# A graph network on one core: the edges' attributes as nine split rows, weights in a new order, one copy for the high part, and four dense layers split

## Chip, cores and metric

One NeuronCore of one Trainium2 chip runs the whole kernel. The metric is the device time of one execution in microseconds (us), the median of three runs. TensorE, VectorE, ScalarE, GpSimd and SyncE are PE, DVE, ACT, POOL and SP in the rows; PEld is TensorE's loading of weights.

## What is computed

Two networks on the same graph of 50000 nodes with 128 features and 12500 edges, each followed by a sum with its input and a layer norm. The first has five Chebyshev layers (widths 128, 256, 256, 256, 256, 128), the second three GIN layers with two attributes per edge:

```
def cheb(h, W, b):                      # dinv from the nodes' in-degrees
    agg = segment_sum((h * dinv)[src], dst)
    return concatenate([h, -(agg * dinv)]) @ W + b
h = tanh(cheb(x, W1, b1)); 3 times: h = tanh(cheb(h, W2, b2)); h = cheb(h, W3, b3)
x = layernorm(x + h)
for i in range(3):
    e = edge_attr @ Wl[i] + bl[i]
    agg = segment_sum(relu(h[src] + e), dst)
    h = leaky_relu((h + agg) @ W[i] + b[i])
x = layernorm(x + h)
```

## The kernel before

Most nodes have no incoming edge, so the work is in two parts. The **dense** part treats all nodes as if they had none: 49 pairs of two blocks of 512 nodes (`PAIRS`; a half is `q`), with five layers each (`dense(k, l, q)`, l = 0 to 4, so "layer one" is l = 1), a norm, and the three GIN layers on the dense result (`gin(k, sub, q)`). The **sparse** part treats the nodes with edges: 25 blocks of 512 slots (`BLOCKS`), in eight phases L1 to L5 and G1 to G3 that follow each other, since each gathers rows that the one before stored. A sparse Chebyshev block is gathered (GpSimd), scaled (ScalarE, `scale`), turned by TensorE and summed by a scan on VectorE (`in`), multiplied (`mm`), put through tanh or a bias (`new`), turned back (`back`) and stored (`rows`, `store_rows`).

One list, `whole_plan()`, sets the order on every engine: each engine walks the list and issues its own part of each step. Pairs 0 to 33 (`FIRST` = 34) run without Chebyshev blocks, beside `gin` steps and the preparation of the edges' tables (`prep`). Pairs 34 to 48 have ten slots each, over which `spread` deals the steps of L1 to L4. The steps of L5 and G1 to G3 are dealt over the last `gin` steps; G3 runs nearly alone. Steps of a phase count `SLOTS` inside and `GAP` at its ends.

Products are f32, or "split": an operand is a high part, rounded to f32r, plus a low part (the rest, also f32r), and a product of two is high x high + high x low + low x high. Dense layer zero, dense layers two and three (`DENSE_SPLIT`) and L2 to L4 are split. In `dense`, ScalarE makes `high` and `h_t` from PSUM, both by tanh, and VectorE makes `low` by a subtraction. In a GIN block, the edges' term e is a product of three rows (two attributes and ones), `pa <- wl_s, attr`, onto which the gathered rows are added by products with the identity:

```
pe.matmul(pa[:, :], wl_s[:, ph - G1, :], attr[q], start=True, stop=False)
for j in range(ST):
    last = pe.matmul(pa[:, j * SR:(j + 1) * SR], gin_got[n % 4][:, j, :],
                     ident[:, :], start=False, stop=j == ST - 1)
```

At the outset SyncE issues the loads of all weights, which all raise `weights_in`; TensorE, ScalarE and VectorE wait for all of them (176), and TensorE for all four splits of weights (`weights_split`, 4) too.

## Time and profile before

| | |
|---|---|
| median of 3 runs | 3206.2 us (3203.61 to 3206.49) |
| the profiled execution, its own time | 3205.56 us |
| its span in the trace | 3203.7 us |
| TensorE busy | 2879.7 us, 90% |
| VectorE, ScalarE, GpSimd busy | 2020.9, 1890.1, 1399.3 us: 63%, 59%, 44% |
| TensorE's granted clock, mean | 0.955 of 2.4 GHz |

Busy time is summed over the span, over stages that have different limits, so the stretches matter more than the shares. A TensorE record ends where the pipeline's end is modelled, so consecutive records overlap: what a product costs is read from the distance of starts.

### The profile page before, as it was taken

To read this page: it belongs to the slowest core of one execution; us is meant where nothing else is said; L and a number is where in the kernel's file an instruction comes from. 1 tells how busy PE (TensorE), PEld (TensorE's weight loads), DVE (VectorE), ACT (ScalarE), POOL (GpSimd) and SP (SyncE) were. 2 spreads that over 40 slices of the span, in tenths; PEclk is the share of its full clock that TensorE was granted. 3 is DMA by queue.
4 is the path that set the end of the run, shared out by engine and by line. 5 is a ranking of instruction groups with operands and counts; after the bars stand their busy time and mean duration, and the time that the engine had idled before them with its cause. 6 is when DMAs were issued, how large, how long until landed. Compare 5 with 4: busy or idle time off the path is not lost. (4 is left out here: it accounts for less than half of the span.)

```text
span 3203.7 us, 38998 instructions
## 1 busy us (share of the span) xinstructions
PE 2879.7 (90%) x11833; PEld 1891.1 (59%) x11833; DVE 2020.9 (63%) x5874; ACT 1890.1 (59%) x3346; POOL 1399.3 (44%) x1315
## 2 busy tenths in 40 slices
PE   7879999999999999989999998999676999998562
PEld 4446666666666656567777776777443555554231
DVE  3777777777777753356656664666587556677443
ACT  4445666666666667767766775777455455554222
POOL 0004777775773000034414442442452652764775
PEclk9989999999999999999999999999999999999776
DMA  2232222224554236546656674665675666785332
GB/s 67 70 89 65 72 64 70 66 81 137 159 159 124 70 110 215 184 146 222 220 171 192 207 223 146 198 218 188 198 230 163 178 210 190 230 248 176 103 96 66
DMA packets 460366, 482.04 MB, mean 150 GB/s; under 512 B 45056, under 2 KB 376915, under 8 KB 460154
## 3 DMA queue, kind: packets, MB, share of 16 engines
q1 hardware_dynamic: 412156, 387.39, 38.6%
q0 software_dynamic: 48000, 92.14, 10.7%
q8 instruction: 97, 1.59, 0.2%
q14 instruction: 113, 0.93, 0.1%
HBM read 250.25 MB, written 229.32 MB: 150 GB/s over the span
## 5 line engine op out<-in xcount | busy, mean ns | idle before, releaser
L794 POOL DMA_INDIRECT got<-h_tab,h_idx x400 | 419.5, 1049 | 1019.1 <-DMA h_tab<-new_rows 534.0
L1150 ACT ACTIVATE h_t<-mm,b_s 128x512 f32<-128x512 f32 x784 | 494.6, 687 | 143.1 <-PE mm L929 141.1
L929 PE MATMUL mm<-h_t,w_s 128*128 128x512 f32 x1176 | 541.9, 599 | 0.1
L1519 DVE TENSOR_TENSOR low<-h_t,high 128x1024 fp32r<-128x1024 f32 x196 | 239.0, 1220 | 386.8 <-ACT h_t L1150 386.8
L1148 ACT ACTIVATE high<-mm,b_s 128x512 fp32r<-128x512 f32 x392 | 247.2, 682 | 215.0 <-PE mm L929 214.9
L929 PEld LDWEIGHTS mm<-h_t,w_s 128*128 128x128 f32 x1176 | 218.4, 194 | 228.0 <-issue 223.8
L929 PE MATMUL mm<-high,w_hi 128*128 128x512 f32 (+1 forms) x784 | 345.2, 440 | 0.1
L929 PE MATMUL mm<-high,w_lo 128*128 128x512 f32 (+1 forms) x784 | 307.8, 393 | 0.0
L794 POOL DMA_INDIRECT got<-g_tab,g_idx x200 | 223.6, 1118 | 155.9 <-DMA g_tab<-new_rows 83.0
L1527 DVE SCALAR_TENSOR_TENSOR y_t<-y_t 128x512 f32<-128x512 f32 x294 | 200.2, 683 | 103.8 <-ACT y_t L1163 103.0
L1547 DVE TENSOR_TENSOR_SCAN agg<-keep,agg,pa 128x512 f32<-128x512 bf16 x125 | 159.8, 1278 | 132.6 <-PE pb L919 132.3
L799 POOL DMA_INDIRECT node_tab<-scatter_val,scatter_idx x100 | 108.5, 1085 | 278.9 <-DVE src_idx L1399 248.7
L929 PE MATMUL mm<-low,w_hi 128*128 128x512 f32 (+1 forms) x784 | 213.0, 394 | 2.6 <-DVE low L1519 2.6
L1195 ACT ACTIVATE scaled<-got,coef 128x256 f32<-128x256 f32 (+1 forms) x500 | 201.5, 479 | 0.9 <-DMA got<-h_tab,h_idx 0.9
L1547 DVE TENSOR_TENSOR_SCAN agg<-keep,agg,scaled 128x512 f32<-128x512 bf16 x75 | 96.2, 1283 | 155.2 <-ACT scaled L1172 155.2
L929 PEld LDWEIGHTS mm<-high,w_hi 128*128 128x128 f32 x784 | 148.5, 189 | 43.7 <-issue 16.2
L929 PEld LDWEIGHTS mm<-high,w_lo 128*128 128x128 f32 x784 | 148.7, 190 | 41.4 <-issue 16.2
L929 PEld LDWEIGHTS mm<-low,w_hi 128*128 128x128 f32 x784 | 148.2, 190 | 35.1 <-DVE low L1519 3.0
L794 POOL DMA_INDIRECT got<-y_tab,y_idx x100 | 111.4, 1114 | 122.9 <-PE pa L1096 55.3
L1270 ACT ACTIVATE new_rows<-new_rows,s_shift,d_rstd 128x128 f32<-128x128 f32 x200 | 79.7, 480 | 140.0 <-DVE s_shift L1506 140.0
L1559 DVE TENSOR_TENSOR state_lo<-state,state_hi 128x1024 fp32r<-128x1024 f32 x75 | 91.7, 1223 | 106.4 <-ACT state_hi L1207 106.4
L1567 DVE TENSOR_TENSOR agg_lo<-agg,agg_hi 128x1024 fp32r<-128x1024 f32 x75 | 91.9, 1225 | 77.4 <-ACT agg_hi L1215 77.1
(215 smaller groups left out, 6609.7 us busy)
## 6 DMA issues: line engine op xcount, KB each, us to landing
state_x<-new SPq DMA_DIRECT2D x100, 512.0 KB, 5.1
h_tab<-new_rows SPq DMA_DIRECT2D x100, 512.0 KB, 6.0
state<-state_x SPq DMA_DIRECT2D x100, 512.0 KB
g_tab<-new_rows SPq DMA_DIRECT2D x100, 256.0 KB, 4.6
x_t<-in_x_turned SPq DMA_DIRECT2D x97, 256.0 KB, 4.2
y_tab<-z_rows SPq DMA_DIRECT2D x97, 256.0 KB, 2.4
y_in<-y_tab SPq DMA_DIRECT2D x79, 256.0 KB, 3.7
out_x<-y_in SPq DMA_DIRECT2D x79, 256.0 KB, 2.5
```

The lines of the kernel that those rows point to most:

```text
L794: pool.indirect_dma_start(out=to, out_offset=None, in_=table, in_offset=bass.IndirectOffsetOnAxis(ap=index, axis=0)).then_inc(done, 16)
L799: pool.indirect_dma_start(out=table, in_=of, in_offset=None, out_offset=bass.IndirectOffsetOnAxis(ap=index, axis=0)).then_inc(done, 16)
L929: last = pe.matmul(to[:, 0:cols], w, m, start=begin and i == 0, stop=end and i == len(weights) - 1)
L1148: act.activation(high[q][:, i, 0:c], mm[q][i][:, 0:c], ACT.Tanh, bias=bias[:, i:i + 1])
L1150: last = act.activation(h_t[q][:, i, 0:c], mm[q][i][:, 0:c], ACT.Tanh, bias=bias[:, i:i + 1])
L1195: last = act.activation(scaled[q][:, j, 0:width], got[q][:, j, 0:width], ACT.Copy, scale=coef[:, t:t + 1])
L1270: last = act.activation(normed[b % 4][:, j, :], normed[b % 4][:, j, :], ACT.Identity, bias=s_shift[:, c:c + 1], scale=d_rstd[2][:, c:c + 1])
L1519: dve.tensor_tensor(out=low[q][:, :, 0:c], in0=h_t[q][:, :, 0:c], in1=high[q][:, :, 0:c].bitcast(f32), op=ALU.subtract).then_inc(h_low, 1)
L1527: dve.scalar_tensor_tensor(out=y_t[q][:, 0:c], in0=y_t[q][:, 0:c], scalar=SLOPE, in1=y_t[q][:, 0:c], op0=ALU.mult, op1=ALU.max).then_inc(g ...
L1547: last = dve.tensor_tensor_scan(agg[q][:, i, :], keep[:, SB * b:SB * (b + 1)], msg[q] if ph in GIN else bank[:, :], agg[1 - q][:, i, SB - ...
L1559: dve.tensor_tensor(out=state_lo[q][:, :, :], in0=state[q][:, :, :], in1=state_hi[q][:, :, :].bitcast(f32), op=ALU.subtract).then_inc(stat ...
L1567: dve.tensor_tensor(out=agg_lo[q][:, :, :], in0=agg[q][:, :, :], in1=agg_hi[q][:, :, :].bitcast(f32), op=ALU.subtract).then_inc(agg_low, 1)
```

## The change

Five edits. (a) **Nine rows**: the three rows of attributes and ones, and the weights for them, are split in high and low and laid out as nine rows (high, high, low against high, low, high) in two new tables in DRAM during the preparation; each GIN block loads nine rows, ScalarE copies them to f32r (`attr` step), and the product is one of f32r. (b) **Weights' order**: w1 and b1 have a semaphore of their own and come first, then w2 and b2; the splits of w2 and w3 and some memsets are moved behind the first nodes' tile (`prep weights`). (c) **High part by one copy**: tanh makes `h_t` alone, and `high` is a copy of it. (d) **Dense layers one to four split** for pairs 34 to 48. (e) In Chebyshev steps `scale` comes first, and a part counts as inside the phase when any of its `in`, `mm` or `back` is.

```
-DENSE_SPLIT = (2, 3)
+SPLIT_FIRST, SPLIT_LATER = (2, 3), (1, 2, 3, 4)
...
-        yield [*(sums + products if ph == L5 else products + sums), ("load_late", ph, s + 1), ("load_res", ph, s - 1),
-               ("scale", ph, s + 1), ("gather", ph, s + 3), ("agg_split", ph, s)]
+        yield [("scale", ph, s + 1), *(sums + products if ph == L5 else products + sums), ("load_late", ph, s + 1), ("load_res", ph, s - 1),
+               ("gather", ph, s + 3), ("agg_split", ph, s)]
...
-        yield [("mm", ph, s - 1, 0), ("new", ph, s - 1, 0), ("load_late", ph, s + 1), ("store_state", ph, s - 1)]
+        yield [("mm", ph, s - 1, 0), ("new", ph, s - 1, 0), ("attr", ph, s + 1), ("load_late", ph, s + 1),
+               ("store_state", ph, s - 1)]
...
-            inside = part[0][2] in range(BLOCKS)
+            inside = any(p[0] in ("in", "mm", "back") and p[2] in range(BLOCKS) for p in part)
...
+    prep[PREP_COLUMNS + 1, 4], prep[PREP_COLUMNS + 2, 4], prep[PREP_COLUMNS + 3, 4] = ["attr"], ["split_attr"], ["store_attr"]
...
-    plan = [("split_x", 0, 0), ("split_x", 0, 1)]
+    plan = [("split_x", 0, 0), ("split_x", 0, 1), ("prep", "weights")]
...
+        def split_layers(k):
+            return SPLIT_FIRST if k < FIRST else SPLIT_LATER
...
-            for tile, view in (
+            for done, tile, view in (
+                (w1_in, w1_s[:, :, :], w1.rearrange("(k p) n -> p k n", p=P)),
+                (w1_in, b1_s[:, :], b1.rearrange("(k p) -> p k", p=P)),
+                (w2_in, w2_s[:, :, :], w2.rearrange("(k p) n -> p k n", p=P)[:, 0:2, :]),
...
+                if what == "store_attr":
+                    sp.wait_ge(attr_split, 2)
+                    for i, (rows, weights) in enumerate(((attr_high, wl_high), (attr_high, wl_low), (attr_low, wl_high))):
+                        at = slice(3 * i, 3 * i + 3)
+                        sp.dma_start(attr_nine[at, :].rearrange("r (t p) -> t r p", p=SR),
+                                     rows.bitcast(f32)).then_inc(nine_out, 16)
+                        sp.dma_start(wl_nine[at, :, :], weights.bitcast(f32)).then_inc(nine_out, 16)
...
-            pe.wait_ge(weights_in, 176)
-            pe.wait_ge(weights_split, 4)
+            pe.wait_ge(weights_split, 1)
...
-                elif l in DENSE_SPLIT:
+                elif l in split_layers(k):
...
-                    pe.wait_ge(attr_in[q], ATTR_AT[n])
+                    pe.wait_ge(attr_ready, n - G1 * BLOCKS + 1)
...
-                    pe.matmul(pa[:, :], wl_s[:, ph - G1, :], attr[q], start=True, stop=False)
+                    pe.matmul(pa[:, :], wl_t[:, ph - G1, :], attr[q], start=True, stop=False)
...
-                if l + 1 in DENSE_SPLIT:
-                    for i in range(2):
-                        act.activation(high[q][:, i, 0:c], mm[q][i][:, 0:c], ACT.Tanh, bias=bias[:, i:i + 1])
                 for i in range(2):
                     last = act.activation(h_t[q][:, i, 0:c], mm[q][i][:, 0:c], ACT.Tanh, bias=bias[:, i:i + 1])
+                if l + 1 in split_layers(k):
+                    last.then_inc(h_made, 1)
+                    act.wait_ge(h_made, low_count(k, l + 1, q))
+                    last = act.activation(high[q][:, :, 0:c], h_t[q][:, :, 0:c], ACT.Copy)
                 last.then_inc(h_ready, 1)
...
+            def attr_round(ph, b):
+
+                n = number(ph, b)
+                q = n % 2
+                if n == number(G1, 0):
+                    act.wait_ge(mm_done, 2 * number(L5, 0))
+                    act.wait_ge(wl_in, 16)
+                    act.activation(wl_t, wl_f, ACT.Copy)
+                act.wait_ge(attr_in[q], ATTR_AT[n])
+                wait(act, turned, n - 1)
+                act.activation(attr[q], attr_f[q], ACT.Copy).then_inc(attr_ready, 1)
```

What moves on the engines, where the prediction speaks of it. On ScalarE in L5, before (L1231 is `new`, L1195 `scale`, L1270 the rows' norm, y_t a `gin` step):

```order
L1231 ACTIVATE new<-pc,b_s 128x512
L1195 ACTIVATE scaled<-got,coef 128x256 x4
L1270 ACTIVATE new_rows<-new_rows,s_shift,d_rstd 128x128 x8
L1163 ACTIVATE y_t<-mm,bg_s 128x512
L1231 ACTIVATE new<-pc,b_s 128x512
L1195 ACTIVATE scaled<-got,coef 128x256 x4
```

and in the changed kernel (L1276 is `new`, L1238 `scale`, L1327 the rows' norm):

```order
L1238 ACTIVATE scaled<-got,coef 128x256 x4
L1276 ACTIVATE new<-pc,b_s 128x512
L1327 ACTIVATE new_rows<-new_rows,s_shift,d_rstd 128x128 x8
L1206 ACTIVATE y_t<-mm,bg_s 128x512
L1238 ACTIVATE scaled<-got,coef 128x256 x4
L1276 ACTIVATE new<-pc,b_s 128x512
```

The scalings of block s+1 have changed places with `new` of block s-1. On ScalarE in G1, before (L1237 and L1243 are `new` and the chain's bias, L1259 and L1263 the evacuations of the rows):

```order
L1172 ACTIVATE scaled<-pa 128x512
L1176 ACTIVATE res<-pb 128x512
L1180 ACTIVATE z_t<-mm 128x512
L1237 ACTIVATE new<-pc,bg_s 128x512
L1243 ACTIVATE w_s<-mm,bg_s 128x512
L1259 ACTIVATE new_rows<-pd 128x4x128
L1263 ACTIVATE new_rows<-pb 128x4x128
```

and in the changed kernel:

```order
L1215 ACTIVATE scaled<-pa 128x512
L1219 ACTIVATE res<-pb 128x512
L1223 ACTIVATE z_t<-mm 128x512
L1282 ACTIVATE new<-pc,bg_s 128x512
L1288 ACTIVATE w_s<-mm,bg_s 128x512
L1321 ACTIVATE state_hi<-new 9x512
L1206 ACTIVATE y_t<-mm,bg_s 128x512
L1304 ACTIVATE new_rows<-pd 128x4x128
L1308 ACTIVATE new_rows<-pb 128x4x128
```

The copy of the nine rows (the tiles `new` and `state_hi` lend their space) stands between the chain's bias and the evacuations. On TensorE, the products stand where they stood, but for a few steps at the phases' ends that are one slot earlier or later.

## Rows read from the trace of the kernel before

**Rows 1.** Windows; us, busy PE, PEld, DVE, ACT, POOL; granted clock, DMA share, GB/s.
```profile
340.00:1105.00 765.00, 764.67 (x2878) 491.89 (x2877) 567.91 (x2160) 489.00 (x816) 486.91 (x449) 1.00 0.36 101
1166.00:2250.00 1084.00, 1045.80 (x4887) 778.16 (x4886) 599.55 (x999) 764.58 (x1360) 323.47 (x300) 0.99 0.61 194
2280.00:2465.00 185.00, 145.57 (x565) 80.96 (x564) 150.78 (x527) 100.15 (x227) 83.25 (x88) 0.97 0.71 211
2500.00:2725.00 225.00, 210.74 (x959) 123.26 (x960) 133.21 (x338) 127.44 (x222) 102.67 (x92) 0.98 0.66 198
2725.00:2955.00 230.00, 216.89 (x886) 119.54 (x885) 164.01 (x453) 117.13 (x193) 141.96 (x124) 0.98 0.74 222
```

**Rows 2.** Page, costliest groups: busy us, mean ns, idle before.
```profile
L929 PE MATMUL mm<-h_t,w_s 128*128 128x512 f32 x1176 | 541.9, 599 | 0.1
```

**Rows 3.** Timeline: f32 weight loads of layer four, then f32r products of L3.
```profile
1837.48 0.19 PEld L929 LDWEIGHTS mm<-h_t,w_s 128*128 128x128 f32 x1 [0.24 <-issue]
1837.91 0.19 PEld L929 LDWEIGHTS mm<-h_t,w_s 128*128 128x128 f32 x1 [0.24 <-issue]
...
1803.35 0.40 PE L929 MATMUL pd<-state_hi,w_lo 128*128 128x512 f32 x1
1803.58 0.39 PE L929 MATMUL pd<-state_lo,w_hi 128*128 128x512 f32 x1
```

**Rows 4.** Timeline of the outset: start us, us, engine, what.
```profile
1.68 0.94 SPq L578 DMA_DIRECT2D w_s<-in_w  x2
...
6.42 0.43 SPq L578 DMA_DIRECT2D bg_s<-in_bg  x1
...
9.67 0.29 DVE L1298 CAST w_hi<-w_s 128x256 fp32r<-128x256 f32 x1 [8.54 <-DMA bg_s<-in_bg]
...
13.13 0.42 DVE L1432 CAST x_hi<-x_t 128x512 fp32r<-128x512 f32 x1
...
14.42 0.77 PE L929 MATMUL mm<-x_hi,w_hi 128*128 128x512 f32 x1 [14.42 <-DVE x_lo L1434]
```

**Rows 5.** Groups by form on ScalarE and VectorE.
```profile
L1148 ACT ACTIVATE high<-mm,b_s 128x512 fp32r<-128x512 f32 x388 | 245.3, 683 | 215.0 <-PE mm L929 214.9
...
L1207 ACT ACTIVATE state_hi<-state 128x1024 fp32r<-128x1024 f32 x75 | 80.4, 1072 | 0.0
...
L1519 DVE TENSOR_TENSOR low<-h_t,high 128x1024 fp32r<-128x1024 f32 x194 | 237.2, 1223 | 385.9 <-ACT h_t L1150 385.9
```

**Rows 6.** TensorE's waits, 1166 to 2250: total us, times, longest.
```profile
PE pc L929 <- DVE agg_lo L1567: 7.2, 5, 5.0
```

**Rows 7.** L5: TensorE's waits, the 25 `new`, and a step's timeline.
```profile
PE pa L919 <- ACT scaled L1195: 25.9, 19, 1.6
...
L1231 ACT ACTIVATE new<-pc,b_s x25: 662/687/690, 2282.3 to 2460.8; 128x512 f32<-128x512 f32 x25
...
2378.59 0.69 ACT L1231 ACTIVATE new<-pc,b_s 128x512 f32<-128x512 f32 x1 [4.19 <-issue]
...
2385.53 0.69 ACT L1231 ACTIVATE new<-pc,b_s 128x512 f32<-128x512 f32 x1 [0.98 <-issue]
2386.12 1.69 ACT L1195 ACTIVATE scaled<-got,coef 128x256 f32<-128x256 f32 x4
...
2387.86 0.66 PE L919 MATMUL pa<-ident,scaled 128*128 128x128 f32 x4 [1.12 <-ACT scaled L1195]
```

**Rows 8.** The three-row product (ns min/median/max) and a wait in G1.
```profile
L1094 PE MATMUL pa<-new,wl_s x150: 587/692/1189, 2498.8 to 3153.1; 3*128 3x512 f32 x150
...
2611.91 0.63 PE L919 MATMUL pb<-ident,scaled 128*128 128x128 f32 x4 [0.97 <-ACT new_rows L1263]
```

**Rows 9.** The chain that ended last, in G3 and in the tail.
```profile
3087.54 1.90 POOL got L794
...
3109.10 1.91 POOL got L794
...
3152.14 2.04 PE pa L1094 x2
```

More of the change, by code:

```diff
@@ L285, in gnn_kernel @@
         src_dst_x = dram("src_dst_x", (EP, H))
+        attr_nine = dram("attr_nine", (9, EP))
+        wl_nine = dram("wl_nine", (9, 3, D))
         ident = sb("ident", [P, P])
@@ L369, in gnn_kernel @@
         own = [scaled[q][:, 0:2, :].rearrange("p a (b f) -> p (a b) f", f=D) for q in range(2)]
-        attr = [new[q][0:3, 1, :] for q in range(2)]
+        attr_f = [new[q][0:9, 1, :] for q in range(2)]
+        attr = [state_hi[q][0:9, 0, :] for q in range(2)]
+        wl_f = z_rows[0][0:9, 0:3, :]
+        wl_t = state_lo[0][0:9, 0, 0:3 * D].rearrange("r (l f) -> r l f", f=D)
         msg = [scaled[q][:, 2:4, :].rearrange("p a b -> p (a b)") for q in range(2)]
@@ L387, in gnn_kernel @@
         w2_rest = got[0][:, 0:2, :]
+        attr_in_rows = flat(scaled[0])[:COLS, 0:3 * SR].rearrange("t (r p) -> t r p", p=SR)
+        attr_high, attr_low = (t[0][:COLS, 0, 0:3 * SR].rearrange("t (r p) -> t r p", p=SR) for t in (state_hi, state_lo))
+        wl_high, wl_low = (t[0][0:3, 1, 0:3 * D].rearrange("r (l f) -> r l f", f=D) for t in (state_hi, state_lo))
         sort_dst, sort_place, sort_diff, sort_less = (
@@ L532, in slot_rows @@
             return table[base:base + EP, :].rearrange("(b j p) f -> b p j f", j=ST, p=SR)[b]
+        def split_layers(k):
+            return SPLIT_FIRST if k < FIRST else SPLIT_LATER
         def low_count(k, l, q):
-            return 2 * len(DENSE_SPLIT) * k + 2 * DENSE_SPLIT.index(l) + q + 1
+            before = len(SPLIT_FIRST) * min(k, FIRST) + len(SPLIT_LATER) * max(k - FIRST, 0)
+            return 2 * before + 2 * split_layers(k).index(l) + q + 1
         plan = whole_plan()
@@ L647, in prep @@
                         load_chunk(c + 1)
+                if what == "attr":
+                    sp.dma_start(attr_in_rows, attr_x.rearrange("r (t p) -> t r p", p=SR)).then_inc(attr_rows_in, 16)
+                if what == "store_attr":
[5 more added lines that the diff above has]
+                        sp.dma_start(wl_nine[at, :, :], weights.bitcast(f32)).then_inc(nine_out, 16)
                 if what == "store_x":
@@ L700, in load @@
                         sp.wait_ge(state_out[q], before(STATE_OUT_AT, n))
-                    sp.dma_start(attr[q], attr_x[:, :].rearrange(
+                        if b == 0:
+                            sp.wait_ge(nine_out, 96)
+                            sp.wait_ge(y_stored[0], 16 * PAIRS)
+                            sp.dma_start(wl_f, wl_nine).then_inc(wl_in, 16)
+                    else:
+                        sp.wait_ge(attr_ready, n - 1 - G1 * BLOCKS)
+                    sp.dma_start(attr_f[q], attr_nine.rearrange(
                         "r (b c) -> b r c", c=SB)[b]).then_inc(attr_in[q], 16)
@@ L940, in dense @@
                 f = lambda i: slice(i * P, (i + 1) * P)
+                if (k, l, q) == (0, 1, 0):
+                    pe.wait_ge(w2_in, 48)
+                if (k, l, q) == (0, 2, 0):
+                    pe.wait_ge(weights_split, 4)
+                    pe.wait_ge(weights_in, 96)
                 if l == 0:
@@ L1274, in _ @@
             run(prep=prep, turn_z=turn_z, dense=dense, gin=gin, scale=scale, state_split=state_split,
-                agg_split=agg_split, new=new_block, rows=rows_block, scale_rows=scale_rows, **{"in": come_in})
+                agg_split=agg_split, new=new_block, rows=rows_block, scale_rows=scale_rows, attr=attr_round, **{"in": come_in})
         @block.vector
@@ L1367, in prep @@
             def prep(what, c=None):
+                if what == "weights":
+                    dve.wait_ge(w2_in, 48)
+                    split_weights(1, w2_s[:, :, :], w2_hi[:, 0:2, :], w2_lo[:, 0:2, :])
+                    split_weights(2, w2_rest, w2_hi[:, 2:4, :], w2_lo[:, 2:4, :])
+                    dve.wait_ge(weights_in, 96)
+                    split_weights(3, w3_s[:, 0:2, :], w3_hi[:, :, :], w3_lo[:, :, :])
+                    for t in (*d_stats, *d_mean_var):
+                        dve.memset(t[:, :, :], 1.0)
+                    dve.memset(column_of_ones[:, :], 1.0)
                 if what == "check":
@@ L1383, in prep @@
                     runs(c)
+                if what == "split_attr":
+                    dve.wait_ge(attr_rows_in, 16)
+                    for i, (of, high_part, low_part) in enumerate(((attr_in_rows, attr_high, attr_low),
+                                                                   (wl_s[:, :, :], wl_high, wl_low))):
+                        dve.tensor_copy(high_part, of).then_inc(attr_split_high, 1)
+                        dve.wait_ge(attr_split_high, i + 1)
+                        dve.tensor_tensor(out=low_part, in0=of, in1=high_part.bitcast(f32), op=ALU.subtract
+                                          ).then_inc(attr_split, 1)
                 if what == "cast":
```

47 lines of the change are left out of this document (23 added, 24 removed).

## The prediction, made before the changed kernel ran

> **What bounds the kernel now.** I read the busy times by stretch first [rows 1]. TensorE is the bound for most of the span: in 340 to 1105 us, dense pairs alone, it is busy for 764.67 of 765 us; in 1166 to 2250 (dense pairs with L1 to L4) for 1045.8 of 1084; in 2500 to 2725 (G1) for 210.7 of 225; in 2725 to 2955 (G2) for 216.9 of 230. No other engine is above 75% there. Two stretches are different. In 2280 to 2465 (L5) TensorE is busy for 145.6 of 185 us, and VectorE for 150.8. After 2955 comes G3, nearly alone: the chain that ended last stays on GpSimd there, with one turn of gathers and scatters every 21.56 us [rows 9], whatever TensorE does. So a microsecond of TensorE is worth one up to 2955, except in L5; in G3 it is worth nothing but at the tail.
>
> **What a product costs.** An f32 product of 128x512 is two records: dense layers one and four are 49 pairs x 12 products = 588, and the trace has 1176 records [rows 2]. The records follow each other 0.43 us apart, so a product costs 0.86 us; a product of rounded operands (f32r) is one record, 0.23 us apart [rows 3]. Three of them cost 0.69, less than the one of 0.86 that they replace. In the Trainium skill, FP8 and Floating Point Precision, section TensorE Precision Notes, true FP32 takes four passes through the array; four passes against three of equal length would save 0.86/4 = 0.215 us for each product replaced instead of 0.17, and my term for the dense layers would be some 39 us instead of 31.
>
> **The outset.** Now all eleven weight loads are waited for: the last is issued at 6.42 and VectorE starts at 9.67, 3.25 us later; it splits all weights until 13.13, then the nodes' tile, and TensorE starts at 14.42 [rows 4]. After the change only w1 and b1 are waited for. b1 is issued behind w1, at about 1.68 + 0.47 = 2.15; with the same 3.25 it has landed at 5.4. The first split takes a quarter of 13.13 - 9.67 at most, 0.9, and the tile's as before 14.42 - 13.13 = 1.3: TensorE starts at about 7.5, **7 us** earlier. The remaining splits (2.6 us) lie under layers zero and one. Bounds 4 (b1's many small pieces land as late as the last now) and 8.
>
> **High part by one copy.** Before, two tanh of 683 ns make the high part and two more make h; after, two tanh, a wait of ScalarE for itself, and one copy of 128x1024, for which state_hi is the row: 1072 ns [rows 5]. 1366 against 1072 and a semaphore: between -0.3 and +0.1 for each of four in a pair. In the 34 first pairs it lies beside a TensorE without gaps [rows 1], ScalarE being 64% busy there: 0 us.
>
> **Layers one and four split, pairs 34 to 48.** For each half pair layer one turns 4 products (3.44 us) into 12 (2.76), layer four 2 (1.72) into 6 (1.38): 1.02 saved, x 2 halves x 15 pairs = **31 us**, at most. Against it stand 60 more copies (1.07) and 60 more subtractions for the low part (1.22) [rows 5]: ScalarE goes from 765 to about 829, VectorE from 600 to 673 of some 1060 us, neither a bound in sum. As a chain they bite in places. In the gaps between the Chebyshev layers dense steps stand alone: layer one then waits for tanh twice and a copy, 2.5 us after layer zero's half, behind only 1.38 us of the other half, so 1.1 us a pair and half a us more around layer four. In the layers a block's scan, copy and subtraction reach the next product just in time: the trace already has 5 such waits, 7.2 us [rows 6], and a subtraction of 1.22 us may now stand before a scan. I take a third off: **20 us**, bounds -5 and 31.
>
> **The scaling goes first.** In L5 ScalarE now runs new(s-1), then the four scalings of block s+1, and TensorE can't turn block s+1 before they end. The loop is closed: turn, products of the block before (four f32 products, 3.44 us), new at 2385.53, scalings 2386.12 to 2387.81, next turn at 2387.86 [rows 7]. The 25 blocks run from 2282.3 to 2460.8, 7.4 us a step; a plain step, of which there are 19, takes 6.9 to 7.3 us (2378.59 to 2385.53), four take 9.4 to 10.6. TensorE waits 25.9 us in it, in 19 places [rows 7]. With the scalings ahead of new they run under the products, since the gathered rows lie ready: the POOL is busy for 83 of 185 us and itself waits for them. The next limits are VectorE, 150.8 of 185 us (6.0 a block), and TensorE 145.6 (5.8). So a step falls to about 6.2, 0.75 x 19 = 14, and a little in the long steps: **15 us**, bounds 3 and 26. In L1 to L4 the move changes nothing on TensorE: `scaled` is needed a whole step later. The weights of four boundary parts fall from 0.8 to 0.5, less than a dense step each; 0 +- 3 us. The move costs new(s-1) 1.7 us of lateness at most, and its reader, the turning back, comes a step later.
>
> **The nine-row product.** In each GIN block the attributes' product of three rows is two records (150 in 75 blocks) [rows 8]; after, one record: 0.86 - 0.23 = 0.63 saved, x 25 = 16 us in each of G1 and G2. Nine rows instead of three cost no column more; the Trainium skill, TensorE: Matmul & The Clock Gate, section Why this matters for your kernels, has a single small-K product take as long as a full one, and the three-row record here is 692 ns in the median, not shorter than the 599 of a full one [rows 2, 8], so the trace agrees. ScalarE gets a copy 9x512 a block, some 0.6 us by the 600 ns of its 128x512 copies, 15% more than its 127 of 225 us. In G1 this copy stands between the chain's bias and the two evacuations of rows for which TensorE waited 0.97 us at 2611.91 [rows 8]; about 0.4 of it comes through in up to 18 blocks, 7 us. In G2 the copy ends just before TensorE asks. G1 9, G2 14: **23 us**, bounds 8 and 32. In G3 the copy is hidden behind GpSimd's 21.56 us; in the tail one record of 2.04 us [rows 9] goes down by some 1.4 us: **1 us**. The extra DMAs (one load and six stores, once, around pairs 7 to 9; one load of nine rows of weights ahead of G1; nine rows a block in place of three) stand on SyncE, whose queue nobody waits for there. SyncE's new wait, for the copy of the block before, comes a step after that copy; behind it stand only the loads of the same step. GpSimd's list is unchanged.
>
> **Sum.** 7 + 20 + 15 + 23 + 1 = 66 us. The profiled execution took 3205.56 us (span 3203.7), the median of the runs is 3206.2; 3205.6 - 66 = 3140.
>
> **The rivals.**
> (1) The dense split gives nothing: the copy and the subtraction come through where the layer chain is tight, 0.5 us in each of 60 places. For it: the 7.2 us of waits for agg_lo that there are; against it: only 5 of them in 75 blocks. Then 3140 + 20 = 3160, up to 3171 where it also delays scans.
> (2) L5 stays at 6.95 us a step, because VectorE (82% busy, with the norms' chain) sets it, and G1 loses its gain to ScalarE: 3140 + 13 + 9 = 3162.
> (3) Everything comes through, with no new wait: 7 + 31 + 25 + 31 + 1 = 95, 3111.
> (4) Slower: the 60 added pairs of copy and subtraction, 2.29 us each, stand on the path of every step, since both engines work in order and the sparse layers' scans queue behind them. In full that is 137 us, against 31 + 46 = 77 gained elsewhere and on TensorE: 3206 + 60 = 3266. It decides from 77/60 = 1.3 us on the path for each. Against it: VectorE would be 63% busy (673 of 1060 us), and TensorE has 3 to 6 us of sparse products between two dense steps.
> (5) Of the change nothing arrives, the PE's order around the boundaries costing what the products give: within 3200 to 3212.
>
> **How the numbers follow.** Forecast 0.60 (3122 to 3156); rival 1 0.14, rival 2 0.10, rival 3 0.09, rival 4 0.04, rival 5 0.03. The range reaches into rivals 1 to 3: 3112 to 3172. A measurement of this kernel tells about 0.2% (6 us) from no change: faster 0.94, same 0.02, slower 0.04.
>
> **What would show it.** First product near 7.5 us instead of 14.42; pairs 8 to 32 still 31.9 us each; the stretch of L1 to L4 some 20 us shorter, with waits of TensorE for `low` of layer one or for agg_lo if rival 1 or 4 holds; L5's steps near 6.2 and no wait for `scaled`; one record instead of two for `pa` and G1 steps 0.3 to 0.6, G2 steps 0.6 shorter; G3 still 21.56 us for two blocks. I am wrong if ScalarE's queue becomes the limit of a stage, or if a granted clock below the 0.99 of [rows 1] goes with the denser f32r stream.

## The result, and the profile after

The changed kernel takes **3184.24 us** in the median of 4 runs (3183.49 to 3188.57), beside 3206.34 (3203.61 to 3207.45, 4 runs) for the kernel before: a ratio of 0.9935, with a 95% interval of 0.9918 to 0.9952. That is 22 us or 0.65% faster, where 66 us were forecast and the range's smallest gain was 34. The profiled execution took 3184.98 us, its span is 3183.2.

The spans are best compared stage by stage, from marks that both traces have (the split of pair 35's nodes on VectorE, and the first and last `new` of a phase). The last column is the forecast.

| stage | before | after | difference | forecast |
|---|---|---|---|---|
| to the split of pair 35 (first product 14.42, now 7.61) | | | -5.1 | -7 |
| from there to the first `new` of L5 | 1111.8 | 1119.3 | **+7.5** | **-20** |
| L5, first to last `new` | 178.5 | 172.0 | -6.5 | -15 |
| gap L5 to G1 | 47.1 | 46.6 | -0.5 | 0 |
| G1, first to last `new` | 202.9 | 196.9 | -6.0 | -9 |
| gap, G2, gap to G3 | 225.3 | 211.9 | -13.4 | -14 |
| G3 | 231.0 | 234.7 | +3.7 | 0 |
| tail | 36.5 | 36.4 | -0.1 | -1 |

The sum is -20.4, the difference of the spans -20.5. The row that stands out is the second: it was to give 20 and took 7.5. A stage is read from one execution of each kernel, so it has some noise: four of the kernels below are the same in the second row's stretch, and it takes 1108.2 to 1112.5 us in them.

The windows of the trace after, in the order of [rows 1], cover the dense pairs alone, L1 to L4, L5, G1 and G2, each moved by some 5 to 20 us with its stage (us, busy PE, PEld, DVE, ACT, POOL; granted clock, DMA share, GB/s). A second line for L1 to L4 has the very window of [rows 1].

```profile
335.00:1100.00 765.00, 764.98 (x2879) 491.58 (x2878) 569.49 (x2166) 480.37 (x720) 482.47 (x449) 1.00 0.36 102
1160.00:2250.00 1090.00, 1029.17 (x5062) 808.85 (x5060) 665.04 (x1057) 810.39 (x1362) 317.21 (x300) 0.98 0.59 193
2282.00:2460.00 178.00, 146.73 (x562) 80.83 (x562) 148.13 (x521) 100.17 (x227) 81.74 (x87) 0.95 0.71 216
2500.00:2705.00 205.00, 185.33 (x908) 115.51 (x908) 124.55 (x307) 130.87 (x237) 90.69 (x84) 1.00 0.69 207
2705.00:2890.00 185.00, 173.90 (x745) 100.50 (x743) 136.42 (x359) 116.88 (x201) 117.32 (x100) 0.98 0.82 248
...
1166.00:2250.00 1084.00, 1024.05 (x5039) 805.41 (x5040) 659.50 (x1043) 804.46 (x1350) 317.21 (x300) 0.98 0.59 193
```

TensorE is as full as before in the dense pairs. In L1 to L4 it is busy for 21.8 us less of the same window (1024.05 against 1045.80), but it did not do more work in it: the time went into gaps. ScalarE rose from 764.58 to 804.46, VectorE from 599.55 to 659.50. The granted clock is 0.98 against 0.99, so the clock has a part in it. The clock has two levels, and at the lower one, 1.2 GHz, products take twice as long: in the trace after, at a granted clock of 0.50, the two records that start at 1169.32 take 1.71 us until the next product, 0.85 each, and at 1.00 such records are 0.43 apart.

```profile
1167.50:1173.50 6.00, 6.00 (x13) 3.40 (x14) 4.05 (x11) 2.44 (x6) 0.00 (x0) 0.50 0.29 97
...
1169.32 1.92 PE L963 MATMUL pc<-agg,w_s 128*128 128x512 f32 x2
1171.03 1.06 PE L953 MATMUL pa<-ident,scaled 128*128 128x128 f32 x4
```

From pair 35 to L5 the clock stood at the lower level for 41.0 us before and for 54.6 after. Half of such time is lost where TensorE had work: by this estimate 11.5 us before and 18.9 after.

TensorE's waits in 1166 to 2250 (total us, times, longest), to be held against [rows 6], and below them three of the kernel before (there L924 is the turning back, `pa` L958 here):

```profile
PE pc L963 <- DVE agg_lo L1637: 18.0, 12, 7.4
PE pa L958 <- issue: 11.7, 12, 2.3
PE mm L963 <- ACT z_rows L1175: 8.0, 4, 4.8
PE pa L958 <- DVE agg L1617: 7.7, 5, 2.2
PE pa L958 <- ACT res L1219: 5.7, 6, 1.1
PE mm L958 <- DVE z_t L1584: 5.2, 3, 3.0
PE mm L963 <- ACT high L1193: 1.7, 3, 0.8
...
PE mm L929 <- ACT z_rows L1136: 13.4, 3, 8.4
PE pa L924 <- issue: 11.0, 10, 1.9
PE pa L924 <- ACT res L1176: 1.0, 1, 1.0
```

Only the last row of the changed kernel is a wait for the new copy itself. Two rows were there before, `issue` as it is and `z_rows` longer. What has come are waits of the sparse layers' products for agg_lo (7.2 to 18.0 us), of their turning back for the scan (0 to 7.7) and for `res` (1.0 to 5.7), and of the dense norm's turn for z_t (0 to 5.2): work that stands behind the new copy and subtraction on ScalarE and VectorE. VectorE's own longest wait, in 1166 to 2280, after and before, shows the same from the other side:

```profile
DVE low L1589 <- ACT high L1193: 222.9, 110, 7.3
...
DVE low L1519 <- ACT h_t L1150: 145.7, 56, 14.4
```

A single hold is no longer than before (2.0 us in the mean, 2.6 before), but there are twice as many.

The outset (start us, us, engine, what) answers to [rows 4]. VectorE begins at 5.65 and TensorE at 7.61:

```profile
2.16 0.47 SPq L597 DMA_DIRECT2D b_s<-in_b  x1
...
5.65 0.29 DVE L1348 CAST w_hi<-w_s 128x256 fp32r<-128x256 f32 x1 [5.65 <-DMA b_s<-in_b]
...
6.32 0.42 DVE L1502 CAST x_hi<-x_t 128x512 fp32r<-128x512 f32 x1
...
7.61 0.77 PE L963 MATMUL mm<-x_hi,w_hi 128*128 128x512 f32 x1 [7.61 <-DVE x_lo L1504]
```

The groups by form of `high` and `low`, the copy of the nine rows, and their product (ns min/median/max), beside [rows 5, 8]:

```profile
L1193 ACT ACTIVATE high<-h_t 128x1024 fp32r<-128x1024 f32 x252 | 266.9, 1059 | 8.0
...
L1321 ACT ACTIVATE state_hi<-new 9x512 fp32r<-9x512 f32 x75 | 46.0, 613 | 1.8 <-DMA new<-attr_nine 1.8
...
L1589 DVE TENSOR_TENSOR low<-h_t,high 128x1024 fp32r<-128x1024 f32 x252 | 307.4, 1220 | 452.8 <-ACT high L1193 452.8
...
L1133 PE MATMUL pa<-state_hi,state_lo x75: 467/497/791, 2493.2 to 3132.7; 9*128 9x512 f32 x75
```

The prices forecast for single instructions were right: 1.06 us for the copy, 1.22 for the subtraction, 0.6 for the nine rows, one record in place of two.

In L5, TensorE's and ScalarE's waits in 2282 to 2457 and the 25 `new` answer to [rows 7]. The wait for `scaled` has fallen from 25.9 us in 19 places to 3.2 in 3, and two others, 11.4 us (agg) and 10.8 (the shift) before, have grown in its place. The clock fell too, from 0.97 to 0.95 in the windows above:

```profile
PE pa L953 <- DVE agg L1617: 24.6, 13, 3.2
PE pa L953 <- ACT scaled L1238: 3.2, 3, 1.3
...
ACT new_rows L1327 <- DVE s_shift L1576: 30.6, 11, 6.5
...
L1276 ACT ACTIVATE new<-pc,b_s x25: 662/687/692, 2284.8 to 2456.8; 128x512 f32<-128x512 f32 x25
```

### The profile page after: what moved, and what is told of

The parts are those of the page before. It is cut to its first block and busy times, and to the rows that moved or that the text cites. A ratio compares the mean times of both kernels' runs of the same rounds, so it can differ in the third digit from the quotient of the medians.

```text
span 3183.2 us, 39372 instructions
## 1 busy us (share of the span) xinstructions
PE 2815.2 (88%) x11938; PEld 1914.0 (60%) x11938; DVE 2091.4 (66%) x5938; ACT 1958.6 (62%) x3286; POOL 1384.6 (43%) x1315
## 5 line engine op out<-in xcount | busy, mean ns | idle before, releaser
L1589 DVE TENSOR_TENSOR low<-h_t,high 128x1024 fp32r<-128x1024 f32 (+1 forms) x256 | 310.8, 1215 | 454.5 <-ACT high L1193 454.5
L963 PE MATMUL mm<-high,w_hi 128*128 128x512 f32 x964 | 420.0, 436 | 1.7 <-ACT high L1193 1.7
L963 PE MATMUL mm<-high,w_lo 128*128 128x512 f32 x964 | 378.7, 393 | 0.0
L963 PE MATMUL mm<-h_t,w_s 128*128 128x512 f32 x816 | 376.6, 599 | 0.2 <-ACT h_t L1189 0.2
L1193 ACT ACTIVATE high<-h_t 128x1024 fp32r<-128x1024 f32 (+1 forms) x256 | 270.0, 1055 | 8.1
L963 PE MATMUL mm<-low,w_hi 128*128 128x512 f32 x964 | 264.4, 394 | 6.9 <-DVE low L1589 6.7
L963 PEld LDWEIGHTS mm<-h_t,w_s 128*128 128x128 f32 x816 | 151.8, 192 | 166.5 <-issue 164.6
L963 PEld LDWEIGHTS mm<-high,w_hi 128*128 128x128 f32 x964 | 183.1, 190 | 51.9 <-issue 16.0
L963 PEld LDWEIGHTS mm<-high,w_lo 128*128 128x128 f32 x964 | 183.1, 190 | 46.6 <-issue 16.0
L1238 ACT ACTIVATE scaled<-got,coef 128x256 f32<-128x256 f32 (+1 forms) x500 | 201.5, 479 | 10.4 <-DMA got<-h_tab,h_idx 10.4
L1260 ACT ACTIVATE agg_hi<-agg 128x1024 fp32r<-128x1024 f32 x75 | 79.4, 1059 | 166.1 <-DVE agg L1617 166.1
L1327 ACT ACTIVATE new_rows<-new_rows,s_shift,d_rstd 128x128 f32<-128x128 f32 x200 | 79.7, 480 | 150.7 <-DVE s_shift L1576 150.7
```

The source lines that it names most:

```text
L963: last = pe.matmul(to[:, 0:cols], w, m, start=begin and i == 0, stop=end and i == len(weights) - 1)
L1193: last = act.activation(high[q][:, :, 0:c], h_t[q][:, :, 0:c], ACT.Copy)
L1238: last = act.activation(scaled[q][:, j, 0:width], got[q][:, j, 0:width], ACT.Copy, scale=coef[:, t:t + 1])
L1260: act.activation(agg_hi[q][:, :, :], agg[q][:, :, :], ACT.Copy).then_inc(agg_high, 1)
L1327: last = act.activation(normed[b % 4][:, j, :], normed[b % 4][:, j, :], ACT.Identity, bias=s_shift[:, c:c + 1], scale=d_rstd[2][:, c:c + 1])
L1589: dve.tensor_tensor(out=low[q][:, :, 0:c], in0=h_t[q][:, :, 0:c], in1=high[q][:, :, 0:c].bitcast(f32), op=ALU.subtract).then_inc(h_low, 1)
```

## The experiments

Times are medians, ratios are to the kernel before, measured beside each kernel on the same chip. The kernel before took 3204.8 to 3208.9 us in these groups, so between groups the ratios are the safer comparison; they follow the means, and 0.001 is 3.2 us. "The stretch" is from pair 35's split to L5's first `new`.

**Which edit costs in L1 to L4?** Four kernels, from the changed one. The first undoes edit (e), the scaling's place and the rule for "inside":

```
-        yield [("scale", ph, s + 1), *(sums + products if ph == L5 else products + sums), ("load_late", ph, s + 1), ("load_res", ph, s - 1),
-               ("gather", ph, s + 3), ("agg_split", ph, s)]
+        yield [*(sums + products if ph == L5 else products + sums), ("load_late", ph, s + 1), ("load_res", ph, s - 1),
+               ("scale", ph, s + 1), ("gather", ph, s + 3), ("agg_split", ph, s)]
...
-            inside = any(p[0] in ("in", "mm", "back") and p[2] in range(BLOCKS) for p in part)
+            inside = part[0][2] in range(BLOCKS)
```

> The changed kernel with edit (e) undone: scale at its old place in all five Chebyshev layers, and the old rule for parts inside a phase. Theory A (the scalings ahead of new, of the copy of res and of the split of agg hold back ScalarE in L1 to L4, and with it the turning back on TensorE): the stretch of L1 to L4 gets 15 to 25 us shorter than in the changed kernel, L5 6 us longer, the whole about 3170. Theory B (the copies and subtractions of the dense split take the gain away): L1 to L4 stay as they are, L5 goes up by 6, the whole about 3190.

3188.59 us, 0.9948 (0.9930 to 0.9966); stretch 1115.9. The second undoes edit (d) alone:

```
-SPLIT_FIRST, SPLIT_LATER = (2, 3), (1, 2, 3, 4)
+SPLIT_FIRST, SPLIT_LATER = (2, 3), (2, 3)
```

> The changed kernel with edit (d) undone: dense layers one and four are plain f32 in all pairs. Theory A: TensorE gets 28 us of product time back and its waits stay, so L1 to L4 are 20 us or more longer than in the changed kernel, the whole about 3205. Theory B: the waits that the 60 copies and 60 subtractions brought go with them, L1 to L4 stay the same or get up to 8 us shorter, the whole 3176 to 3186.

**3175.55 us**, 0.9900 (0.9882 to 0.9917); stretch 1108.8. The third has the scaling first in L5 alone:

```
-        yield [("scale", ph, s + 1), *(sums + products if ph == L5 else products + sums), ("load_late", ph, s + 1), ("load_res", ph, s - 1),
-               ("gather", ph, s + 3), ("agg_split", ph, s)]
+        scale = [("scale", ph, s + 1)]
+        yield [*(scale if ph == L5 else []), *(sums + products if ph == L5 else products + sums),
+               ("load_late", ph, s + 1), ("load_res", ph, s - 1), *(scale if ph != L5 else []),
+               ("gather", ph, s + 3), ("agg_split", ph, s)]
```

> The changed kernel with scale first in L5 alone, at its old place in L1 to L4. Theory A: L1 to L4 15 to 25 us shorter, L5 as in the changed kernel, the whole about 3164. Theory B: as the changed kernel, 3184.

3184.00 us, 0.9924 (0.9906 to 0.9943); stretch 1116.9. The fourth undoes both (d) and (e):

> The changed kernel with (d) and (e) both undone; what is left are the nine rows, the weights' order and the one copy. Both theories: the start gives 6 us, G1 and G2 17, L1 to L4 and L5 as before the change: about 3183. If the two edits disturb only each other, this is no better than the changed kernel and e1 is the fastest of the four.

3180.59 us, 0.9918 (0.9900 to 0.9935); stretch 1107.3. The theory that the scaling's new place costs in L1 to L4 falls: the stretch is 3.4 us shorter without it at most. The dense split costs 8 to 9 us with the scaling in either place (3188.6 against 3180.6, and 3184.2 against 3175.6), 10 to 11 by the ratios; in the stretch 8.6 and 10.5.

**Is it a fixed price, or lost cover?** By the distance of starts a block of twelve f32r products takes 2.84 us in these traces (0.237 each, the slower first step included) for 3.44 of f32, and a block of six 1.48 for 1.72: 23 us less of product time for the split in the stretch, which holds 28 half pairs. Against it stand TensorE's waits and the clock. The table has for each kernel the stretch, TensorE's waits in it, and what the lower clock cost there (the estimate of above: half of the time at 1.2 GHz in which TensorE did not wait):

| kernel | stretch | waits | lower clock |
|---|---|---|---|
| before | 1111.8 | 53.6 | 11.5 |
| changed | 1119.3 | 75.0 | 18.9 |
| (e) undone | 1115.9 | 73.3 | 18.2 |
| (d) undone | 1108.8 | 50.6 | 11.5 |
| both undone | 1107.3 | 52.0 | 8.8 |
| the added work alone (below) | 1136.9 | 70.5 | 13.8 |
| the added copy alone (below) | 1121.0 | 59.6 | 13.7 |
| low parts of layers one and four put off (below) | 1107.9 | 66.1 | 17.5 |
| all four low parts put off (below) | 1092.7 | 55.5 | 12.5 |

With the split, TensorE waits 21 to 24 us more, about what its products save, and the lower clock costs 7 to 9 us more, about what the stretch loses. What set off the lower clock is not shown. Is the price of the split the same wherever the added work stands? Two kernels split one of the layers only, `SPLIT_LATER = (1, 2, 3)` and `(2, 3, 4)`:

> Of the late pairs' added splits only that of dense layer one is kept (layers one, two and three split, layer four in f32); all else is the changed kernel. Reference: the kernel without either added split took 3175.5, the changed kernel 3184. Theory 'fixed price' (each added copy and subtraction costs TensorE some 0.55 us wherever it stands, and the split gives back what its products are shorter by, two thirds of it in layer one): layer one nearly pays for itself, 3176. Rival 'uncovered chain' (the copy and the subtraction hurt only where the products behind which they lay have become shorter, and these are layer one's twelve short ones): layer one carries the loss, 3182 or more.

3177.21 us (3171.39 to 3184.65), 0.9919 (0.9902 to 0.9935).

> Of the late pairs' added splits only that of dense layer four is kept (layers two, three and four split, layer one in f32). 'Fixed price': the same copy and subtraction for half the saving, 3183 to 3184. 'Uncovered chain': little, 3176 to 3179.

3187.08 us, 0.9941 (0.9925 to 0.9958). Two more keep f32 products in both layers, but do the copy and the subtraction, or the copy alone. Nothing reads the parts; TensorE awaits the low part ahead of the layer's last product:

```
                 if l + 1 in split_layers(k):
...
+                if extra(k, l + 1, q):
+                    last.then_inc(extra_made, 1)
+                    act.wait_ge(extra_made, extra(k, l + 1, q))
+                    last = act.activation(high[q][:, :, 0:c], h_t[q][:, :, 0:c], ACT.Copy)
...
+                elif extra(k, l + 1, q):
+                    dve.wait_ge(h_ready, 8 * k + 2 * l + q + 1)
+                    dve.tensor_tensor(out=low[q][:, :, 0:c], in0=h_t[q][:, :, 0:c],
+                                      in1=high[q][:, :, 0:c].bitcast(f32), op=ALU.subtract).then_inc(extra_low, 1)
```

> Dense layers one and four of the late pairs go back to f32 products (as in the kernel that took 3175.5), but ScalarE still makes the high part by its copy ahead of the product, and VectorE the low part, which TensorE awaits before the layer's last product; nothing reads either value. So TensorE's products stay long and only the added work is there. 'Fixed price': 3175.5 + 31 = 3206. 'Uncovered chain' (the longer f32 products cover it): 3178 to 3185.

**3205.41 us**, 0.9997 (0.9987 to 1.0007).

> As the run before, but with ScalarE's added copy alone: VectorE makes no low part for layers one and four of the late pairs, products in f32. If ScalarE's copy (on the way from tanh to the product, and ahead of the sparse layers' work in its queue) is what costs, most of the last run's excess over 3175.5 stays, 0.8 of it or more; if VectorE's subtraction ahead of the scans is, less than a third stays; if both cost alike, half.

3188.22 us (3186.22 to 3200.12), 0.9953 (0.9937 to 0.9968). The first three came out within 4 us of the fixed price, and far from the rival; for the fourth no time had been named. The copy and the subtraction of layers one and four cost 0.9997 - 0.9900 of 3206 = 31 us (some 7 either way), 0.5 us for each of 60, and 28 by the stretch. The copy alone costs 13 by the medians, 17 by the ratios, 12 by the stretch, so the subtraction costs the other 14 to 17. Of the price the shorter products give back 20 to 21, less than they save by their starts, as the lower clock takes 5 more. Layer one about pays for itself (the stretch is 1107.8 us with it alone, 1108.8 with neither); layer four, with the same price and half the products, doesn't (1120.7). TensorE's waits in the kernel with the added work alone are almost those of the changed one:

```profile
PE pc L967 <- DVE agg_lo L1651: 14.8, 11, 6.9
PE pa L962 <- issue: 11.0, 12, 1.7
...
PE pa L962 <- DVE agg L1631: 7.7, 5, 2.2
PE pa L962 <- ACT res L1229: 6.4, 6, 1.1
PE mm L962 <- DVE z_t L1594: 4.0, 3, 2.6
```

**How does the subtraction cost 14 to 17 us?** One place of the changed kernel's trace shows it, a block of L1. The turned rows of the next block are in `pb` at about 1230.4. The scan that reads them starts at 1232.62 only, since VectorE has stood for 6.80 us at `low`, for ScalarE's copy, then subtracts, then splits the next nodes' tile; and TensorE's turning back, which needs the bank that the scan reads, waits 1.70 us:

```profile
1229.32 1.06 ACT L1193 ACTIVATE high<-h_t 128x1024 fp32r<-128x1024 f32 x1
...
1229.97 0.60 PE L953 MATMUL pb<-ident,scaled 128*128 128x128 f32 x4
...
1230.41 1.23 DVE L1589 TENSOR_TENSOR low<-h_t,high 128x1024 fp32r<-128x1024 f32 x1 [6.80 <-ACT high L1193]
...
1232.62 1.27 DVE L1617 TENSOR_TENSOR_SCAN agg<-keep,agg,pa 128x512 f32<-128x512 bf16 x1
...
1233.99 0.63 PE L958 MATMUL pa<-ident,new 128*128 128x128 f32 x4 [1.70 <-DVE agg L1617]
```

A first try gave the subtraction to GpSimd, the rest as in the changed kernel (GpSimd's branch is shown; VectorE skips it, and TensorE waits for it):

```
+            def dense(k, l, q):
+                if extra(k, l + 1, q):
+                    _, tiles, rows = dense_blocks(k)[q]
+                    c = tiles * rows
+                    pool.wait_ge(h_ready, 8 * k + 2 * l + q + 1)
+                    pool.tensor_tensor(out=low[q][:, :, 0:c], in0=h_t[q][:, :, 0:c],
+                                       in1=high[q][:, :, 0:c].bitcast(f32), op=ALU.subtract).then_inc(extra_low, 1)
```

> The changed kernel with all four layers split in the late pairs, but the low parts of layers one and four are made by GpSimd (idle for 70% of that stretch) in place of VectorE. Copy and subtraction cost some 30 us in 60 places, 13 of them by the copy alone. Theory: the other 17 are VectorE's queue, in which the subtraction stands ahead of the scans and sums; with the subtraction gone from it, 3184 - 17 = 3167. Rival: GpSimd's subtraction is so much longer that TensorE waits for low, or its gathers come late behind it: 3184 or more.

3185.99 us, 0.9940 (0.9926 to 0.9953): the rival. TensorE's waits before the turning back fell from 25.1 to 18.9 us, as the theory has it, but TensorE now waits for the low part itself:

```profile
L940 POOL TENSOR_TENSOR low<-h_t,high 128x1024 fp32r<-128x1024 f32 x55 | 131.3, 2390 | 304.3 <-ACT high L1212 301.3 <-DMA h_tab<-new_rows 2.8
...
PE mm L975 <- POOL low L940: 20.5, 6, 7.2
```

GpSimd takes 2390 ns where VectorE takes 1220, 1.96 times as long. The Trainium skill, GPSIMD Engine Reference, section Engine selection, has GpSimd about two times slower for elementwise work with two inputs, and this trace agrees.

So the same instruction was left on VectorE and moved in its order, first for layers one and four, then for all four layers of the late pairs:

```
                 elif l + 1 in split_layers(k):
-                    dve.wait_ge(h_ready, 8 * k + 2 * l + q + 1)
-                    dve.tensor_tensor(out=low[q][:, :, 0:c], in0=h_t[q][:, :, 0:c],
-                                      in1=high[q][:, :, 0:c].bitcast(f32), op=ALU.subtract).then_inc(h_low, 1)
+                    if k >= FIRST and l + 1 in (1, 4):
+                        held.append((k, l, q, c))
+                    else:
+                        make_low(k, l, q, c)
...
             def dense(k, l, q):
...
+                while held:
+                    make_low(*held.pop())
```

> The changed kernel with all four layers split, but on VectorE the low parts for dense layers one and four of the late pairs stand just ahead of VectorE's next dense step, behind the sparse part that follows the dense slot, in place of ahead of it; work and engine are the same. Theory: the subtraction costs because VectorE stands at its head of line for ScalarE's copy, with scans and sums queued behind it; put off, it finds the copy ready, and of its 17 us some 12 go: 3184 - 12 = 3172 (TensorE's waits before turning back fall). Rival: its own length on VectorE costs, or TensorE now waits for low: 3182 or more.

**3171.09 us**, 0.9896 (0.9881 to 0.9911).

> As the run before, for all four layers of the late pairs, so that VectorE's waits for ScalarE's copy (222.9 us in 110 places) have nothing queued behind them that TensorE needs. Theory: twice the effect, 3184 - 24 = 3160. Rival: in layers two and three the scans were already covered, and low is late for TensorE instead: 3172 or more.

**3164.99 us**, 0.9871 (0.9856 to 0.9886). The first hit its 3172; 13 us (some 7 either way) were order, not work: the stretch fell by 11.4, and the clock had no part in it (18.9 and 17.5 in the table). VectorE's busy time in 1166 to 2250 is what it was (662.32 against 659.50), but its wait for the copy fell from 222.9 us to 115.9. The second lies between the theory's 3160 and the rival's 3172; of its 26.6 us in the stretch 6 are the clock's. The scan of this place, in the kernel with the low parts of layers one and four put off, stands ahead of the subtraction, and TensorE's turning back waits for ScalarE's `res` alone, 1.07 us in place of 1.70:

```profile
1229.10 1.28 DVE L1627 TENSOR_TENSOR_SCAN agg<-keep,agg,pa 128x512 f32<-128x512 bf16 x1 [5.96 <-PE pb L953]
1230.30 1.20 DVE L1583 TENSOR_TENSOR low<-h_t,high 128x1024 fp32r<-128x1024 f32 x1
...
1231.86 0.63 PE L958 MATMUL pa<-ident,new 128*128 128x128 f32 x4 [1.07 <-ACT res L1219]
```

What it costs in turn is small: TensorE waits for `low` for 7.2 us in 4 places with all four put off. The stretch is 1107.9 us and 1092.7, against 1119.3; TensorE's waits before turning back fall from 25.1 to 18.8 and 12.9 (12.0 without the split). The rest of the price, 13 to 17 us for ScalarE's copy in its own queue, was not moved.

**L5 and G1.** In L5 ScalarE waits 30.6 us for the shift of the rows' norm, a chain of small steps on VectorE, with `new`, y_t and the next scaling queued behind it. This kernel, and the next two, start from that of 3175.55 us:

```
     def begin(what, at):
+        if what == "norm_slots" and at[0] == L5 and at[1] % 2 == 0 and at[1] + 1 < BLOCKS:
+            return
         put(what, None)
...
+        if ph == L5:
+            steps[what] += [("later",)] * 18
         for r in range(b - b % 2, b + 1):
             steps[what] += [("scale_rows", ph, r), ("store_scaled", ph, r)]
```

> The kernel of 3175.5 us with ScalarE's scaling of the normed rows in L5 (eight instructions, 3.2 us) put off by about one step, so that it stands behind the scaling of the gathered rows and behind new, and the shift from VectorE that it awaits is there when its turn comes; nothing is left out. Theory: L5 stays at 172 us for 25 blocks because ScalarE stands at its head of line for that shift (29.4 us in 11 places) with new, y_t and the next scaling queued behind it, while VectorE waits 20 us for y_t: the steps come down towards VectorE's work of 145 us in 170, L5 to 155 to 160, the whole to 3160 to 3164. Rival: VectorE's work sets the step and the wait of ScalarE costs nothing: within 3 us of 3175.5.

**3161.66 us**, 0.9865 (0.9850 to 0.9880). L5 takes 158.3 us in place of 171.9. No wait for the shift is left; VectorE is now busy for 136 of 145 us, so it is close to being the bound (here `new` is at L1280). By the estimate of above, 3 of the 13.6 us are the clock's, 0.96 in L5 without the move and 0.98 with it:

```profile
L1280 ACT ACTIVATE new<-pc,b_s x25: 665/687/688, 2269.3 to 2427.7; 128x512 f32<-128x512 f32 x25
...
PE pa L957 <- DVE agg L1621: 17.3, 13, 2.5
...
2285.00:2430.00 145.00, 124.23 (x489) 68.30 (x488) 136.18 (x493) 90.21 (x205) 69.51 (x74) 0.98 0.75 234
```

In GIN the copy of the nine rows was moved behind the evacuations, alone and with the move above:

```
-        yield [("mm", ph, s - 1, 0), ("new", ph, s - 1, 0), ("attr", ph, s + 1), ("load_late", ph, s + 1),
+        yield [("mm", ph, s - 1, 0), ("new", ph, s - 1, 0), ("load_late", ph, s + 1),
                ("store_state", ph, s - 1)]
-        yield [("back", ph, s - 2), ("rows", ph, s - 2), ("norm_slots", ph, s - 2), ("store_rows", ph, s - 2)]
+        yield [("back", ph, s - 2), ("rows", ph, s - 2), ("attr", ph, s + 2), ("norm_slots", ph, s - 2), ("store_rows", ph, s - 2)]
```

> The kernel of 3175.5 us (no added split in the late pairs), with the copy of the nine rows moved in a GIN step from between the chain's bias and the evacuations of the rows to behind them, one block further ahead; nothing is left out. Theory: in G1 this copy holds the evacuation back, for which TensorE waits 18.3 us in 22 places; without it in the way the wait falls back to the 9.7 of before and G1 gets 6 to 9 us shorter: 3167 to 3170. Rival: the place of the copy is indifferent, since ScalarE must do it anyhow and the wait only moves, to the attributes' product or the chain's turning: 3174 to 3177.

3176.01 us, 0.9905 (0.9891 to 0.9918).

> The kernel of 3175.5 us with both moves, the attributes' copy behind the evacuations and the normed rows' scaling in L5 put off. The stages follow each other, so the gains should add: by both theories 3175.5 - 7 - 13 = 3155, by both rivals 3175.

3158.24 us, 0.9857 (0.9842 to 0.9872). Inconclusive as a whole: alone the copy's move gave nothing in the median, beside the other move 3.4 us, and the intervals overlap. The stages tell a little more: G1 goes from 198.5 to 193.3 and G3 from 236.3 to 232.1 (with the other move 198.6 to 193.9, and 235.7 to 231.9), though 1.7 us of each gain in G1 are the clock, 0.99 without the move and 1.00 with it. In the profiled execution with the move alone the parts ahead of L5, in which the two kernels are equal, were 7 us longer. TensorE's wait in G1 is 18.3 us in 22 places without the move, and with it:

```profile
PE pb L953 <- ACT new_rows L1308: 11.0, 15, 1.0
```

**Together.** All low parts put off, with both moves; and the same without the added splits of layers one and four:

> The run before with the two other moves (the attributes' copy behind the evacuations; in L5 the normed rows' scaling put off), which together took 3175.5 to 3158.2. If the gains add and the theory holds: 3160 - 17 = 3143. By the rival: 3172 - 17 = 3155.

**3147.58 us** (3143.66 to 3151.74), 0.9819 (0.9805 to 0.9832).

> The kernel of 3158.2 us (both moves, layers one and four of the late pairs in f32), with the low parts of layers two and three put off on VectorE. Theory: 3158 - 12 = 3146, so that with VectorE's queue out of the way the added splits (run before) are worth a few us or nothing. Rival: nothing changes, 3156 to 3160.

3149.99 us (3148.27 to 3155.86), 0.9829 (0.9816 to 0.9843). The first is the fastest of all, 37 us under the changed kernel. With VectorE's order mended, the added splits no longer cost, and whether they gain as a whole can't be told: the intervals overlap. The stretch alone is 8 us shorter with them (1092.8 against 1100.8), the stages behind it are longer.

## Why the prediction was wrong

The time, 3184, lies above the range that ended at 3172.

- **Layers one and four split, 20 us gained forecast, 7.5 lost in the stretch: the step that failed.** The product side was a little too high (31; starts give 25 in all, 23 of it in the stretch, 0.237 apart and not 0.23). The other side was sized wrongly: "I take a third off", 11 us, for 60 copies and 60 subtractions. They cost 31 by the kernel with the added work alone, 0.5 us for each pair. I had looked for the price in the dense chain, as waits for tanh and copy, and at the busy shares, neither near its bound. TensorE's wait for the copy is only 1.7 us in the changed kernel. The price was paid by what stands behind them in two queues that go in order: VectorE held at `low` for ScalarE's copy, with the sparse scan behind it, and TensorE's turning back waiting for the scan's bank. The text had the very mechanism, "a subtraction of 1.22 us may now stand before a scan", and gave it a length of 1.22, where VectorE was held for up to 7.3 us ahead of it. The prediction's last sign, a granted clock below 0.99, came as well, and it is no small part: with the split the lower clock cost 7 to 9 us more in the stretch. Against this the stretch is 4.5 us shorter than before with (d) and (e) undone, of which 3 are the clock's and the rest lies within the noise.
- **The scaling first in L5, 15 forecast, 6.5 measured (7.1 and 7.0 by the kernels with and without it; L5 takes 176.0 us in the kernel that has it in L5 alone and 175.8 with GpSimd's subtraction, some 3 less than without it, and why is open).** The wait for `scaled` went, as said. But the step did not fall to 6.2 us: the 24 steps, mostly 6.95 before, are now uneven, 4.8 to 13.3 and 7.2 in the mean. ScalarE's wait for the norm's shift took the place of the old one, and the queue with it, and the lower clock cost 3 us more. Rival 2 had named the norms' chain, though as VectorE's load, and it was ScalarE's place in line: with the normed rows' scaling put off the step is 6.6 us, and then VectorE's load is near its bound. In L1 to L4 the move cost 1.5 and 3.4 us of the stretch, for the forecast 0 +- 3.
- **The nine rows, 23 forecast.** G1 gave 6.0 for 9, G2 10.1 for 14, with 3.3 more in the gaps around G2. TensorE's wait for the evacuations in G1 went from 8.1 us to 18.4: the wait that was foreseen, but 10 us of it for 7. The single product costs what was said; in the Trainium skill, TensorE: Matmul & The Clock Gate, section Why this matters for your kernels, a product with a small K takes as long as a full one, and the nine-row record agrees: 497 ns in the median, where the dense layers' full f32r records take 393 to 436 in the mean. What failed is "in G3 the copy is hidden behind GpSimd's 21.56 us": G3 became 3.7 us longer, and came back to 232 when the copy went a block further ahead, in two kernels.
- **The outset, 7 forecast.** First product at 7.61, as worked out (7.5); 5.1 are left at pair 35. The first pair is 1.0 us longer, with the other splits of weights under its first layers. The rest lies in pairs 1 to 8, whose length differs by up to 4 us among the traces of kernels that are equal there.
- **One copy for the high part, 0 forecast:** right in the dense pairs alone, which leave TensorE full, 764.98 of 765 us. It was not undone by itself.
- **The size of the product's gain.** The kernels give 23 us in the stretch by starts, and 20 to 21 by times. The Trainium skill, FP8 and Floating Point Precision, section TensorE Precision Notes, has true FP32 take four passes, by which I had estimated 39. Here the two records of an f32 product take 0.86 us and an f32r product 0.237, 3.6 to one and not four, and the measurement decides.
- **The rivals.** Rival 1 (0.5 us in each of 60 places) was right in its price, and rival 2 in its places, L5 and G1. They exclude nothing of each other, and together they make 3140 + 20 + 13 + 9 = 3182. I had given a chance to each alone and none to both, so the range ended too early. That 3182 is so near 3184 is partly luck: the stretch missed its forecast by 27.5 us and not 20, L5 by 8.5 and not 13, G1 by 3 and not 9, and G3 by 3.7, which no rival had.

Two things stay open. The copy's 13 to 17 us were measured, but ScalarE's order was not changed to see how much of them is queue. And what makes the lower clock more frequent with the split was not tested.

## What to carry to other kernels

Price an added instruction on a busy in-order engine by how long the engine is held at it, wait included, and by what is queued behind it, not by its length or the engine's busy share: here 2.3 us of work on two engines 60 to 75% busy cost 0.5 us each time, and more than a third of it went when a subtraction was moved behind the scan that it had held up. When a faster product needs helpers on other engines, time a kernel with the helpers and the slow product: it gives the price alone. Rivals that don't exclude each other need a case together. And compare the granted clock over the whole stretch before ruling it out: 0.99 against 0.98 was 7 us here.

## What the runs showed of the hardware

- An f32 product of 128x512 is two records 0.43 us apart; f32r products follow each other at 0.237 in blocks of twelve, so three for one f32 product save 0.15 us, and that is all that can pay for making two parts (all at a granted clock of 1.00).
- At a granted clock of 0.50 (1.2 GHz) the records of an f32 product are 0.85 us apart. In the stretch of 1110 to 1120 us this level was granted for 41 us before and 55 after.
- The subtraction of two 128x1024 operands takes 1.22 us on VectorE and 2.39 on GpSimd.
- A product of nine f32r rows is one record of 497 ns, of three f32 rows two of 692.
